# Negatives found by a minimum per tile instead of a mask, and row sums and last normalisations moved, in a two-layer graph kernel

## The chip, the cores and the metric

One core of one Trainium2 chip. The metric is the device time of one execution in microseconds; a kernel's time is the median of its runs.

## What is computed

Two graph layers over 2048 nodes with 128 features, one adjacency matrix for both. Cut to what matters:

```python
# layer 0: GRU on (adj without diagonal) @ x, plus a GRU on a 3-head attention
hp = (adj > 0) @ (x @ W[h]);  hm = (adj < 0) @ (x @ W[h])
e_plus  = leaky_relu(concat([hp, hm], 1) @ a[h]);  e_minus = leaky_relu(concat([hm, hp], 1) @ a[h])
att = where(adj > 0, e_plus[None, :], NEG_INF); att = where(adj < 0, e_minus[None, :], att)
edge_support += (softmax(att, axis=1) * adj) @ (x @ W[h])          # mean over the heads
x = layernorm(x + diag * edge_output + diag * node_output)
# layer 1: normalised adjacency times a projection
A = adj + I;  r = rowsum(A) ** -0.5
x = layernorm(x + (r[:, None] * A * r[None, :]) @ (x @ W1.T + b1))
```

The adjacency of the inputs has no negative entry, so `e_minus` never decides. The kernel doesn't know that ahead: it finds out on the chip, and branches to `fast()` where there is none and the scores span less than a bound, and to `general()` otherwise.

## The kernel before

The adjacency is 16 MB in f32, cut into 16 tiles of 128 rows (1 MB). `ring` holds 8 tiles in SBUF. SyncE (SP) issues all large loads in one fixed order, each behind a semaphore that says its slot is free.

*First stage.* For each tile `jb` of the transposed adjacency `block_prepared` on VectorE (from line 1157) zeroes the diagonal (L1162, multiplication by `offdiag`) and writes `neg`, the mask of entries below zero in bf16, in two buffers (L1165). ScalarE writes `sign`, which is kept whole in fp8 (L758). TensorE multiplies tiles in pairs: `block_sums` (L1859) three f32 products of 512 columns a tile, each of two passes, then `block_masks` four narrow products with `sign` (L1866) and four with `neg` (L1870) a tile, in four strips of 32 columns at once. All eight go into one bank, whose rows hold the scores and in row 0 of each strip the count of negatives, for which `uneg` has a column of ones. The last increments `mask_mm_done`, on which VectorE waits for `neg`'s buffers and SP for the ring's slots. ScalarE also sums four tiles of the untransposed adjacency between the signs (L754).

*Between the stages.* `first_sums` on TensorE (L1918) takes the last 512 columns from four square loads; between its parts `columns` turns the scores, and VectorE finds extremes, bounds and `neg_flag`. `early_sums(0, 3)` on ScalarE sums three more tiles ahead of the table's exponential (L785), which VectorE splits in three (L1231) for `level_denominators` (L1978, 192 narrow products). Then come the gates of the edge GRU (`edge_gates`, `edge_out`, L798), the other row sums, and the logarithm of the denominators: `log_guess` and `log_better` on VectorE, `log_exp` on ScalarE (L849). The logarithms are written to memory and read back as rows. In ScalarE's order `sums_tile(12)` and `sums_tile(13)` stand ahead of `edge_out(1, "R")` and `log_exp(0)`.

SP issues eight loads for `early_sums` ahead of its branch, the last four each behind an earlier sum; the loads for tiles 12 to 15 are issued in its `fast()`, behind further sums. On SP `general()` stands first in the program and `fast()` in the Else.

*The loop.* 64 blocks (4 chunks of 512 columns, 16 tiles): three depths on VectorE (L1402) and ScalarE (L836), one exponential (L843), one multiplication with the adjacency (L1419), three products (L2007). The node GRU and the first layernorm of a chunk run beside the next chunk, and `conv` (L2059), the product of layer 1, beside the last chunk and behind it.

*The tail.* The output leaves TensorE in five `PIECES` of 4, 4, 4, 2, 2 tiles. A piece is copied by ScalarE (L950), turned (L1966), scaled and added by VectorE (L1587), and its statistics are taken (L1373). Three `GROUPS` of tiles, (0, 8), (8, 12), (12, 16), then get moments (L1379 to L1390), a power on POOL (L660) and a shift (`shift_piece`, L1366). ScalarE normalises 14 of the 16 tiles (`shifted`, L814), all of them behind its copy of the last piece, VectorE the last two (L1600). SP stores a group once its tiles are normalised.

Of the kernel before, what the change touches and what calls it, by code (L numbers as in the profile page):

```python
# [7 lines left out]
P = 128  # L8
N = 2048
HEADS = 3  # L10
NB = N // P
# [106 lines left out]
GROUPS = [(0, 8), (8, 12), (12, 16)]  # L118
SHIFT_BEHIND = [2, 4]
# [14 lines left out]
def position(j):  # L134

    return TPC * (j % TPC) + j // TPC
# [62 lines left out]
def build(nc, t):  # L199
    with ExitStack() as ctx:  # L200
# [53 lines left out]
        nmin1 = sb("nmin1", [P, 1])  # L254
        neg_count = sb("neg_count", [1, 1])
# [42 lines left out]
        def early(first, words):  # L298
# [51 lines left out]
            column_mm column_scaled column_ready extreme extreme_mm bound term_step term_exp terms_ready flag_step flagged  # L350
# [55 lines left out]
        def _(sp):  # L406
# [123 lines left out]
            def general():  # L530
                sp.wait_ge(S["minus_out"], NC)
# [194 lines left out]
        def _(act):  # L726
# [55 lines left out]
            early_sums(0, 3)  # L782
# [34 lines left out]
            def fast():  # L817
# [86 lines left out]
                edge_candidate(1)  # L904
                edge_out(2)
# [41 lines left out]
                for n, (first, last) in enumerate(PIECES):  # L947
# [4 lines left out]
                for n, (first, last) in enumerate(GROUPS):  # L952
                    act.wait_ge(S["fin_shift"], n + 1)
                    for i in range(first, min(last, NB - VECTOR_TILES)):
                        shifted(i)

            def general():
# [127 lines left out]
                early_sums(3, 8)  # L1085
# [4 lines left out]
                act.wait_ge(S["edge_vec"], EDGE_OPS * NC)  # L1090
                for k in range(RING, SLOTS):
                    act.wait_ge(loads[k], 16 * SQUARE_LOADS)
# [31 lines left out]
        def _(dve):  # L1124
# [14 lines left out]
            def split_projections():  # L1139
# [3 lines left out]
                dve.wait_ge(S["zeroed"], 3)  # L1143
                V.memset(uneg[:, :, 0:1], 1.0).then_inc(S["zeroed"], 1)
                dve.wait_ge(S["u_split"], 1)
                for s in range(2):
                    V.tensor_tensor(uw[:, :, 3 * s:3 * s + 3], uf[:, :, 0:3], uf[:, :, 3:6],
                                    ALU.add).then_inc(S["u_split"], 1)
                split(uf, upos, 0, 3)
                split(uw, uneg, SPLIT, 3 + SPLIT - 1)  # L1150
# [6 lines left out]
            def block_prepared(jb):  # L1157
# [6 lines left out]
                need(dve, S["mask_mm_done"], jb - 1)  # L1164
                V.tensor_scalar(neg[:, jb % 2, :], ring[:, k, :], 0.0, None, ALU.is_lt).then_inc(S["neg_ready"], 1)  # L1165
# [18 lines left out]
            V.tensor_reduce(extremes[:, 2 * HEADS:KINDS], column_scores[:, :, 2 * HEADS:KINDS].rearrange("p b r -> p r b"),  # L1184
                            AX_X, ALU.max).then_inc(S["column_ready"], 1)
# [1128 lines left out]
```

## Time and profile before

| | us |
|---|---|
| median of 3 runs | 391.79 (389.96 to 394.06) |
| profiled execution | 387.95 |
| its span | 386.1 |

| engine | busy us | share of the span |
|---|---|---|
| TensorE (PE) | 366.1 | 95% |
| ScalarE (ACT) | 277.3 | 72% |
| VectorE (DVE) | 249.4 | 65% |
| POOL | 25.2 | 7% |

The span runs from the first to the last recorded work of one profiled execution; the 1.85 us between it and that execution's time lie around it. The busy shares are means over stages with different limits. The 16 transfer engines moved 76.63 MB, most of it in the first 110 us. The granted clock of TensorE has a mean of 0.991 of full speed.

### The profile page before, as it was taken

To read this page: it belongs to the slowest core of one execution; us is meant where nothing else is said; L and a number is where in the kernel's file an instruction comes from. 1 tells how busy PE (TensorE), PEld (TensorE's weight loads), DVE (VectorE), ACT (ScalarE), POOL (GpSimd) and SP (SyncE) were. 2 spreads that over 40 slices of the span, in tenths; PEclk is the share of its full clock that TensorE was granted. 3 is DMA by queue.
4 is the path that set the end of the run, shared out by engine and by line. 5 is a ranking of instruction groups with operands and counts; after the bars stand their busy time and mean duration, and the time that the engine had idled before them with its cause. 6 is when DMAs were issued, how large, how long until landed. Compare 5 with 4: busy or idle time off the path is not lost.

```text
span 386.1 us, 3695 instructions
## 1 busy us (share of the span) xinstructions
PE 366.1 (95%) x1236; PEld 169.1 (44%) x1236; DVE 249.4 (65%) x468; ACT 277.3 (72%) x338; POOL 25.2 (7%) x31
## 2 busy tenths in 40 slices
PE   7999999999978998999999899999999999999990
PEld 2543434444533433444444444444444454455460
DVE  0353535036258999977899989999794755473153
ACT  3685698259678999899999999999996651401115
POOL 1000000100000003000000500004000001001021
PEclk9999999999999999999999999999999999999996
DMA  7999999999764022241455622232002339453004
GB/s 246 377 414 420 422 385 339 399 415 413 322 231 163 4 107 109 109 182 52 178 217 217 226 107 103 109 137 109 0 2 109 138 147 382 205 217 109 0 2 115
DMA packets 24686, 76.63 MB, mean 198 GB/s; under 512 B 2977, under 2 KB 8786, under 8 KB 18514
## 3 DMA queue, kind: packets, MB, share of 16 engines
q1 hardware_dynamic: 23362, 75.68, 50.9%
q10 hardware_dynamic: 1296, 0.63, 0.7%
q8 instruction: 12, 0.20, 0.2%
q14 instruction: 16, 0.13, 0.1%
HBM read 75.22 MB, written 1.07 MB: 198 GB/s over the span
## 4 chain that ended last, share of the span: by engine, by line
PE 47%; ACT 25%; DVE 9%; DMA 9%; issue 7%; ACTq 1%; DVEq 0%
PE ps L2059 14%; ACT arena L843 11%; PE ps L1859 11%; PE ps L2007 11%; ACT arena L836 10%; DMA ring<-in_adj 9%; DVE arena L1419 4%; PE ps L1881 3%; DVE arena L1402 2%; PE ps L2022 1%; ACT arena L814 1%; PE ps L2024 1%; PE ps L1866 1%; ACTq L730 1%; ACT arena L754 1%
## 5 line engine op out<-in xcount | busy, mean ns | idle before, releaser
L2007 PE MATMUL ps<-arena 128*128 128x512 f32 x384 | 170.9, 595 | 5.0 <-DVE arena L1419 5.0
L1419 DVE TENSOR_TENSOR arena<-arena,ring 128x1536 f32<-128x1536 f32 x64 | 112.4, 1757 | 9.2 <-ACT arena L843 9.1
L2007 PEld LDWEIGHTS ps<-arena 128*128 128x128 f32 x384 | 71.6, 190 | 96.6 <-issue 80.5
L843 ACT ACTIVATE arena<-arena 128x1536 f32<-128x1536 f32 x64 | 94.7, 1480 | 6.5 <-DVE arena L1402 2.9
L836 ACT ACTIVATE arena<-arena,neg_depth 128x512 f32<-128x512 f32 x116 | 77.2, 708 | 9.1 <-PE ps L2007 9.1
L2059 PE MATMUL ps<-ring,supT 128*128 128x512 f32 (+1 forms) x160 | 58.1, 507 | 0.0
L1402 DVE TENSOR_SCALAR arena<-arena,neg_depth 128x512 f32<-128x512 f32 x76 | 36.4, 493 | 11.2 <-PE ps L2007 11.2
L1859 PE MATMUL ps<-ring,x_nat 128*128 128x512 f32 x96 | 43.2, 600 | 0.0
L2059 PEld LDWEIGHTS ps<-ring,supT 128*128 128x128 f32 x160 | 29.9, 190 | 24.7 <-issue 23.4
L758 ACT ACTIVATE arena<-ring 128x2048 fp8e4<-128x2048 f32 x16 | 29.8, 1900 | 10.1 <-DVE ring L1162 10.1
L1165 DVE TENSOR_SCALAR arena<-ring 128x2048 bf16<-128x2048 f32 x16 | 19.6, 1227 | 20.2 <-PE ps L1870 19.9
L754 ACT ACTIVATE arena<-ring 128x2048 bf16<-128x2048 f32 x12 | 22.9, 1908 | 9.2 <-DMA ring<-in_adj 9.1
L1859 PEld LDWEIGHTS ps<-ring,x_nat 128*128 128x128 f32 x96 | 17.7, 190 | 22.4 <-issue 21.9
L655 POOL TENSOR_TENSOR powers<-powers,minus_half 128x8 f32<-128x8 f32 x4 | 9.4, 2362 | 177.3 <-DVE powers L1344 177.3
L950 ACT ACTIVATE arena<-ps 128x512 f32<-128x512 f32 (+1 forms) x5 | 2.6, 512 | 23.9 <-PE ps L2059 23.9
L640 POOL TENSOR_TENSOR ring<-ring,offdiag 128x128 f32<-128x128 f32 x16 | 10.3, 672 | 139.2 <-DMA ring<-in_adjT 139.2
L1162 DVE TENSOR_TENSOR ring<-ring,offdiag 128x128 f32<-128x128 f32 x16 | 4.6, 287 | 17.0 <-DMA ring<-in_adjT 17.0
L1918 PE MATMUL ps<-ring,x_nat 128*128 128x512 f32 x32 | 14.6, 601 | 0.4 <-POOL ring L640 0.4
L1587 DVE SCALAR_TENSOR_TENSOR arena<-ps,r_all,nsT 128x128 f32<-128x128 f32 x16 | 4.6, 345 | 15.3 <-PE ps L1966 15.3
L885 ACT ACTIVATE x1s<-l1b,r_chunk 128x128 f32<-128x128 f32 x16 | 5.1, 388 | 11.8 <-DVE r_chunk L1351 11.8
L1881 PE MATMUL ps<-gatW,xT 128*128 128x384 f32 x32 | 12.2, 506 | 1.4 <-DMA xT<-in_xT 0.9
L798 ACT ACTIVATE g_h<-ps,bhh 128x512 f32<-128x512 f32 x8 | 5.4, 675 | 10.5 <-PE ps L2024 10.4
(160 smaller groups left out, 290.4 us busy)
## 6 DMA issues: line engine op xcount, KB each, us to landing
ring<-in_adjT SPq DMA_DIRECT2D x48, 1024.0 KB, 7.0
ring<-in_adj SPq DMA_DIRECT2D x16, 1024.0 KB, 9.3
arena<-lse_rows SPq DMA_DIRECT2D x4, 768.0 KB, 6.2
xT<-in_xT SPq DMA_DIRECT2D x4, 256.0 KB, 5.4
arena<-in_diag_row SPq DMA_DIRECT2D x4, 256.0 KB, 6.3
x_nat<-in_x SPq DMA_DIRECT2D x1, 768.0 KB, 14.1
out<-arena SPq DMA_DIRECT2D x1, 512.0 KB, 4.0
x_nat<-in_x SPq DMA_DIRECT2D x1, 256.0 KB, 8.4
```

Source lines behind the costliest of these rows:

```text
L754: return nc.scalar.activation(out, ring[:, slot, :], ACT.Copy, accum_out=rowsum[:, bass.ds(i, 1)])
L758: nc.scalar.activation(sign[:, jb, :], ring[:, row_slot(jb), :], ACT.Sign, saturate=False).then_inc(S["sign_ready"], 1)
L836: last = nc.scalar.activation(weights[:, j % ESLOT, h, :], lse_row[:, c % 2, h, :], ACT.Relu, bias=row_depth[:, column:column + 1])
L843: nc.scalar.activation(weights[:, b % ESLOT, :, :], weights[:, b % ESLOT, :, :], ACT.Exp, scale=-1.0).then_inc(S["exp_block"], 1)
L1165: V.tensor_scalar(neg[:, jb % 2, :], ring[:, k, :], 0.0, None, ALU.is_lt).then_inc(S["neg_ready"], 1)
L1402: last = V.tensor_scalar(weights[:, j % ESLOT, h, :], lse_row[:, c % 2, h, :], row_depth[:, column:column + 1], 0.0, ALU.add, ALU.max)
L1419: V.tensor_tensor(weights[:, e, :, :], weights[:, e, :, :], adj_block.unsqueeze(1).broadcast_to([P, HEADS, BANK]), ALU.mult).then_inc(S["w ...
L1859: mm(ps[:, c, :], x_nat[:, jb, :], ring[:, row_slot(jb), c * BANK:(c + 1) * BANK], start=jb == 0, stop=jb == NB - 1, skip_group_check=True)
L1881: mm(bank, xT[:, j * P:(j + 1) * P], gatW[:, :, :].rearrange("p h f -> p (h f)"), start=True, stop=True).then_inc(S["gat_mm"], 1)
L1918: last = mm(ps[:, 0, :], x_nat[:, j, :], ring[:, RING + g, b * BANK:(b + 1) * BANK], start=j == 0, stop=j == NB - 1, skip_group_check=True)
L2007: last = mm(ps[:, acc_bank(c), :], gat_x[:, j, h, :], weights[:, j % ESLOT, h, :], start=j == 0 and h == 0, stop=j == NB - 1 and h == HEAD ...
L2059: return mm(conv_bank(n), gmat[:, jb, :], ring[:, slot, first * P:last * P], start=jb == 0, stop=stop, skip_group_check=True)
```

## The change

Four things. The mask `neg` and its products leave the common path: VectorE takes instead the minimum of each tile (`low`), then the minimum of these (`lowest`), and compares it with zero for the flag. The strips of the negative side, with new loads of the 16 tiles, move to the general path. One sum moves from ahead of the table's exponential to behind the edge gates, and tile 13's sum from ahead of the first logarithm step to ahead of `edge_out(2)`. The last normalisations get four groups instead of three and are spread between ScalarE's copies.

```diff
-GROUPS = [(0, 8), (8, 12), (12, 16)]
-SHIFT_BEHIND = [2, 4]
+GROUPS = [(0, 4), (4, 8), (8, 12), (12, 16)]
+SHIFT_BEHIND = {1: 2, 2: 4}
...
-            early_sums(0, 3)
+            early_sums(0, 2)
...
                 edge_out(0, "RHI")
-                early_sums(3, 5)
+                early_sums(2, 4)
                 edge_candidate(0)
                 edge_out(0, "Z")
-                early_sums(5, 8)
+                early_sums(4, 8)
                 sums_tile(12)
-                sums_tile(13)
                 edge_out(1, "R")
                 log_exp(0)
...
                 edge_candidate(1)
+                sums_tile(13)
                 edge_out(2)
...
-                for n, (first, last) in enumerate(PIECES):
+                def piece_out(n):
+
+                    first, last = PIECES[n]
                     act.wait_ge(S["conv_out"], n + 1)
                     bank = CONV_BANKS[n] if n < NC else 0
                     nc.scalar.activation(outT[:, first * P:last * P], ps[:, bank, 0:(last - first) * P],
                                          ACT.Copy).then_inc(S["outT_done"], 1)
-                for n, (first, last) in enumerate(GROUPS):
+
+                def group_shifted(n, first, last):
+
                     act.wait_ge(S["fin_shift"], n + 1)
-                    for i in range(first, min(last, NB - VECTOR_TILES)):
+                    for i in range(first, last):
                         shifted(i)
+
+                piece_out(0)
+                piece_out(1)
+                group_shifted(0, 0, 4)
+                piece_out(2)
+                piece_out(3)
+                group_shifted(1, 4, 6)
+                piece_out(4)
+                group_shifted(1, 6, 8)
+                group_shifted(2, 8, 12)
+                group_shifted(3, 12, NB - VECTOR_TILES)
...
-                V.memset(uneg[:, :, 0:1], 1.0).then_inc(S["zeroed"], 1)
...
                 split(uf, upos, 0, 3)
-                split(uw, uneg, SPLIT, 3 + SPLIT - 1)
...
-                need(dve, S["mask_mm_done"], jb - 1)
-                V.tensor_scalar(neg[:, jb % 2, :], ring[:, k, :], 0.0, None, ALU.is_lt).then_inc(S["neg_ready"], 1)
+                V.tensor_reduce(low[:, jb:jb + 1], ring[:, k, :], AX_X, ALU.min).then_inc(S["neg_ready"], 1)
...
+            dve.wait_ge(S["neg_ready"], NB)
+            V.tensor_reduce(lowest[:, :], low[:, :], AX_X, ALU.min).then_inc(S["low_ready"], 1)
...
-            V.tensor_reduce(extremes[:, 2 * HEADS:KINDS], column_scores[:, :, 2 * HEADS:KINDS].rearrange("p b r -> p r b"),
-                            AX_X, ALU.max).then_inc(S["column_ready"], 1)
+            dve.wait_ge(S["low_ready"], 1)
+            V.tensor_scalar(extremes[:, 2 * HEADS:KINDS], lowest[:, :], 0.0, None, ALU.is_lt).then_inc(S["column_ready"], 1)
...
                 for n, (first, last) in enumerate(PIECES):
+                    if n == 1:
+                        shift_piece(0, *GROUPS[0])
                     dve.wait_ge(S["out_tr"], n + 1)
...
                 pe.wait_ge(S["sign_ready"], jb + 1)
-                for c in range(NC):
-                    mm(ps[STRIP * c:STRIP * (c + 1), ROW_BANK, :], upos[:, position(jb), :],
-                       sign[:, jb, c * BANK:(c + 1) * BANK], start=jb == 0, stop=False, skip_group_check=True)
                 pe.wait_ge(S["neg_ready"], jb + 1)
                 for c in range(NC):
-                    last = mm(ps[STRIP * c:STRIP * (c + 1), ROW_BANK, :], uneg[:, position(jb), :],
-                              neg[:, jb % 2, c * BANK:(c + 1) * BANK], start=False, stop=jb == NB - 1,
+                    last = mm(ps[STRIP * c:STRIP * (c + 1), ROW_BANK, :], upos[:, position(jb), :],
+                              sign[:, jb, c * BANK:(c + 1) * BANK], start=jb == 0, stop=jb == NB - 1,
                               skip_group_check=True)
                 last.then_inc(S["mask_mm_done"], 1)
```

The rest of the diff is the general path: on SP 16 more loads ahead of the others, on VectorE the second split, the diagonal and the mask of each tile, on TensorE the products with `neg` into another bank and `columns` a second time.

## Rows read from the trace of the kernel before

**Rows 1.** The page: busy shares by engine, and the transfer engines in 40 slices.
```profile
PE 366.1 (95%) x1236; PEld 169.1 (44%) x1236; DVE 249.4 (65%) x468; ACT 277.3 (72%) x338; POOL 25.2 (7%) x31
...
DMA  7999999999764022241455622232002339453004
```

**Rows 2.** Chain of waits that ended last: start us, us, what.
```profile
69.76 15.70 DMA ring<-in_adj
...
99.10 7.14 DMA ring<-in_adj
...
118.43 0.80 DVE arena L1402 x2
```

**Rows 3.** Groups by shape: line, engine, operation, shapes, count, busy us, mean ns, idle.
```profile
L1165 DVE TENSOR_SCALAR arena<-ring 128x2048 bf16<-128x2048 f32 x16 | 19.6, 1227 | 20.2 <-PE ps L1870 19.9
...
L1870 PE MATMUL ps<-arena 128*32 128x512 bf16 x64 | 6.2, 379 | 0.0
...
L1162 DVE TENSOR_TENSOR ring<-ring,offdiag 128x128 f32<-128x128 f32 x16 | 4.6, 287 | 17.0 <-DMA ring<-in_adjT 17.0
...
L1193 DVE TENSOR_REDUCE tops<-ps 7x1 f32<-7x128 f32 x1 | 0.3, 279 | 2.5 <-PE ps L1951 2.5
...
L1188 DVE TENSOR_REDUCE extremes<-scol 128x3 f32<-128x48 f32 x1 | 0.2, 239 | 0.0
...
L1184 DVE TENSOR_REDUCE extremes<-ps 128x1 f32<-128x16 f32 x1 | 0.2, 165 | 0.0
...
L1205 DVE TENSOR_REDUCE wide<-spans 1x1 f32<-1x3 f32 x1 | 0.1, 145 | 0.0
```

**Rows 4.** Timeline of the first stage (start us, us), then busy by stretch.
```profile
51.10 5.42 PE L1859 MATMUL ps<-ring,x_nat 128*128 128x512 f32 x12
57.43 5.42 PE L1859 MATMUL ps<-ring,x_nat 128*128 128x512 f32 x12
62.78 0.40 PE L1866 MATMUL ps<-arena 128*32 128x512 fp8e4 x4
63.00 0.39 PE L1870 MATMUL ps<-arena 128*32 128x512 bf16 x4
...
56.20 0.29 DVE L1162 TENSOR_TENSOR ring<-ring,offdiag 128x128 f32<-128x128 f32 x1 [2.64 <-DMA ring<-in_adjT]
...
57.11 0.80 SPq L408 DMA_DIRECT2D ring<-in_adjT  x2
...
70.05 1.70 POOL L640 TENSOR_TENSOR ring<-ring,offdiag 128x128 f32<-128x128 f32 x4 [57.13 <-DMA ring<-in_adjT]
...
57.00:60.00 3.00, 3.00 (x18) 1.25 (x8) 1.93 (x3) 3.00 (x4) 0.00 (x0) 1.00 0.77 259
```

The last row's columns are the stretch, its length, the busy time of PE, PEld, DVE, ACT and POOL with their counts, the granted clock, the share of the transfer engines and GB/s.

**Rows 5.** Timeline from the fourth early sum to the loop.
```profile
90.16 1.92 ACT L754 ACTIVATE arena<-ring 128x2048 bf16<-128x2048 f32 x1
91.69 10.54 PE L1978 MATMUL ps<-arena,supT 128*32 128x512 fp8e4 x192 [0.47 <-DVE supT L1231]
92.20 0.33 SPq L408 DMA_DIRECT2D ring<-in_adj  x1
98.70 0.34 SPq L408 DMA_DIRECT2D ring<-in_adj  x1
103.55 1.91 ACT L754 ACTIVATE arena<-ring 128x2048 bf16<-128x2048 f32 x1 [1.59 <-DMA ring<-in_adj]
108.74 0.23 ACT L849 ACTIVATE exp_cols<-log_cols 128x48 f32<-128x48 f32 x1
114.78 0.69 ACT L798 ACTIVATE g_i<-ps,bih 128x512 f32<-128x512 f32 x1 [0.17 <-PE ps L1941]
```

**Rows 6.** Timeline of the tail.
```profile
376.63 0.38 ACT L950 ACTIVATE arena<-ps 128x256 f32<-128x256 f32 x1 [2.43 <-PE ps L2059]
376.91 5.48 ACT L814 ACTIVATE arena<-arena 128x128 f32<-128x128 f32 x14
380.41 0.16 DVE L1366 SCALAR_TENSOR_TENSOR arena<-arena 128x4 f32<-128x4 f32 x1 [1.12 <-POOL arena L660]
```

More of the change, by code:

```diff
@@ L530, in general @@
             def general():
+                for jb in range(NB):
+                    if jb < RING:
+                        sp.wait_ge(S["ns_mm"], 1)
+                    else:
+                        sp.wait_ge(S["minus_mask_mm"], jb - RING + 1)
+                    load(RING + jb % RING, t["adjT"][jb * P:(jb + 1) * P, :])
                 sp.wait_ge(S["minus_out"], NC)
@@ L1084, in general @@
                 first_rows_out()
-                early_sums(3, 8)
+                early_sums(2, 8)
                 act.wait_ge(S["gate_ready"], 1)
@@ L1090, in general @@
                 act.wait_ge(S["edge_vec"], EDGE_OPS * NC)
+                act.wait_ge(S["column_mm"], 2)
+                nc.scalar.activation(scol[:, :, :], column_scores[:, :, 0:2 * HEADS], ACT.Copy,
+                                     scale=ALPHA).then_inc(S["column_scaled"], 1)
                 for k in range(RING, SLOTS):
@@ L1590, in fast @@
                     final_stats(first, last)
-                    for g, (start, end) in enumerate(GROUPS[:-1]):
-                        if SHIFT_BEHIND[g] == n:
-                            shift_piece(g, start, end)
+                    for g, behind in SHIFT_BEHIND.items():
+                        if behind == n:
+                            shift_piece(g, *GROUPS[g])
                     for g, (start, end) in enumerate(GROUPS):
@@ L1786, in general @@
                     edge_mixed(i)
+                split(uw, uneg, SPLIT, 3 + SPLIT - 1)
+                dve.wait_ge(S["early_sum"], len(EARLY_TILES))
+                for jb in range(NB):
+                    k = RING + jb % RING
+                    dve.wait_ge(loads[k], 16 * (SQUARE_LOADS + jb // RING + 1))
+                    d = ring[:, k, jb * P:(jb + 1) * P]
+                    V.tensor_tensor(d, d, offdiag[:, :], ALU.mult).then_inc(S["minus_diag"], 1)
+                    dve.wait_ge(S["minus_diag"], jb + 1)
+                    need(dve, S["minus_mask_mm"], jb - 1)
+                    V.tensor_scalar(neg[:, jb % 2, :], ring[:, k, :], 0.0, None, ALU.is_lt).then_inc(S["minus_mask"], 1)
+                dve.wait_ge(S["minus_mask_mm"], NB)
+                V.tensor_tensor(score_rows, score_rows, ps[:, LEVEL_BANK, :], ALU.add).then_inc(S["minus_added"], 1)
+                dve.wait_ge(S["column_scaled"], 2)
+                V.tensor_tensor(scol[:, :, :], column_scores[:, :, 0:2 * HEADS], scol[:, :, :],
+                                ALU.min).then_inc(S["column_ready"], 1)
                 dve.wait_ge(S["ns_mm"], 1)
@@ L2201, in general @@
                 pe.wait_ge(S["ns_early"], NC)
+                pe.wait_ge(S["upos_ready"], 2 * SPLIT)
+                for jb in range(NB):
+                    pe.wait_ge(S["minus_mask"], jb + 1)
+                    for c in range(NC):
+                        last = mm(ps[STRIP * c:STRIP * (c + 1), LEVEL_BANK, :], uneg[:, position(jb), :],
+                                  neg[:, jb % 2, c * BANK:(c + 1) * BANK], start=jb == 0, stop=jb == NB - 1,
+                                  skip_group_check=True)
+                    last.then_inc(S["minus_mask_mm"], 1)
+                pe.wait_ge(S["minus_added"], 1)
+                columns()
+                pe.wait_ge(S["column_ready"], 3)
                 spread_scores(0)
```

10 lines of the change are left out of this document (6 added, 4 removed).

## The prediction, made before the kernel was run

> **What bounds the kernel now.** I read the page first, then the chain of waits, then the timelines of the two stretches that the diff touches. The page [rows 1] shows TensorE 95% busy over the span of 386.1 us, but that is an average. The chain [rows 2] shows who really decides: from 69.76 us a transfer of adjacency rows, at 99.10 us another, then a row sum on ScalarE, then two depths on VectorE at 118.43 us with which the 64-block loop begins. Between 120 and 262 us the whole chain (not shown) is ScalarE's clamps and exponentials with VectorE's multiplications between them, and from 264 us it is TensorE. So a change ahead of the loop counts only if the start of the loop moves, and it is then carried through; the tail behind TensorE's last product counts by itself.
>
> **The first stage.** Two tiles make a pair: 12 f32 passes, then 16 mask passes. Pairs start at 51.10 and 57.43 us [rows 4]: a period of 6.33 us with no idle time between. The mask passes overlap four at a time: an instruction lasts 379 ns [rows 3], but the four groups of a pair start about 0.215 us apart (62.78, 63.00 and so on, [rows 4]), 0.86 us for the pair. VectorE waits in this stage, for TensorE because `neg` has two buffers, and for transfers from tile 12 on: 2.64 us before the tile at 56.20 [rows 4]. The transfers are nearly saturated: from 57 to 60 us the share falls to 0.77 [rows 4], otherwise it is about 1, as the page shows.
>
> **The change part by part.**
>
> 1. *The mask of negatives goes.* Of 64 mask passes by `sign` and 64 by `neg` the second 64 go, two groups a pair: 8 x 2 x 0.215 = 3.44 us of TensorE. The masks would end at 70.15 - 3.44 = 66.7 us if nothing else bound them.
>
> 2. *The minimum per tile.* A TENSOR_SCALAR of 1227 ns becomes a TENSOR_REDUCE over 2048 elements. No row has that shape. From below: 128 elements take 279 ns and 16 take 165, both from PSUM, 1.02 ns an element, so 0.15 + 2048 x 1.02 = 2.2 us. From above: the row of 48 elements strided by head takes 239 ns and a reduction of 3 elements 145, 2.1 ns an element, so 4.4 us. I take 2.3, since the contiguous row is the nearer form [rows 3]. With the 0.29 us of the diagonal a tile costs VectorE 2.6 us against TensorE's 2.95 (5.9 a pair after part 1), and the wait for `neg`'s buffer is gone. VectorE reaches tile 2 at about 20.9 us (21.60 before, less 0.7 for the half of the splits that goes), so by its own pace it ends tile 15 at 20.9 + 14 x 2.6 = 57.3. The transfers come later than that: the added 1.1 us a tile is hidden behind TensorE and the transfers. Uncovered it would cost 16 x 1.1 = 17.6 us. The Trainium skill speaks against this edit: "VectorE: DVE Perf Modes", section "The perf-mode tier table", gives the reduction only the 1x mode where the scalar operation has 2x in f32, 1227 ns at 2048 elements, and its rules section calls it the slowest operation, to be kept off the hot path. The trace agrees with the 1227 ns. For a 1x operation on two tensors the page has 2293 ns, so an estimate by it is the value taken here, and the sum stays.
>
> 3. *What the transfers leave of it.* SP issues tiles 14 and 15 at 57.11 us behind masks of the pair before [rows 4]; the gap there (1 - 0.77 of 3 us, and the start of it, some 1.2 us at most) is all that earlier masks can fill. Tile 12 still lands at about 56.1, where TensorE would want it at 57.43 - 6 x 0.43 = 54.9. So pair 6 starts near 56.4; ScalarE, which has four row sums of 2.1 us between signs here and can't run them before their rows land, ends the sign of tile 13 at about 62.1; pair 7 runs to 67.8 and its masks to 68.2, 1.9 us earlier. The first square lands at 70.05 [rows 4] less 1.2 = 68.85, and TensorE's `first_sums` starts at 69.3 instead of 70.56. From here -1.2 us is the working value (bounds 0 and -3.4).
>
> 4. *Two row sums moved.* `early_sums(0, 2)` instead of `(0, 3)` ahead of the table's exponential. The exponential (87.39 before) can start at max(second sum 85.0 - 1.2, VectorE's second term step 85.2 - 1.2) = 84.0, and the terms are ready some 3.4 us behind its end, 88.2. TensorE's edge gates end at 91.2 - 1.2 = 90.0, so the levels start there and not at 91.69 [rows 5]: -1.7 us for the denominators. The price lies on ScalarE. The third sum now stands behind g_i, which waits for TensorE: gates start 84.7, g_i is read at 88.2 to 88.9, then sums three and four end at 91.0 and 93.1. Before, the fourth (at 90.16, [rows 5]) ended at 92.15, and SP's load issued at 92.20 waited for it. So that load comes 0.95 us later. SP then branches to `fast`, and its next issue is at 98.70, 6.5 us later [rows 5], although the fifth sum, for which it waits, ended at 94.3. I keep the 6.5 us: issue at 99.6. "Runtime: NRT & Kernel Launch", section "Instruction fetch mechanics", of the Trainium skill says that a taken branch out of the fetched window has its target fetched by DMA; the 6.5 us fit, and by that rule the delay could shrink where the transfers drain earlier.
>
> 5. *The thirteenth sum off the logarithm's way.* Tile 12 landed 4.8 us behind its issue (98.70 to 103.55, [rows 5]); now 104.5, sum until 106.5, g_r until 107.1, and the logarithm's first exponential at 107.15 instead of 108.74: -1.6 us. The sum of tile 13 (2.1 us) now stands between `edge_candidate(1)` and `edge_out(2)`, still ahead of the loop: candidate 1 ends at 112.9 - 1.6 = 111.3, the sum at 113.3, three gates of 0.6 at 115.2 (g_i ended at 115.47 before, [rows 5]), VectorE's two operations and the tanh follow as before, and the depths start at 118.0 instead of 118.43. The waits for TensorE that stood there (0.22, 0.17, 1.03 us) absorb part. So the loop starts 0.4 us earlier. The row transfer for the loop isn't late: it was issued at 113.04 and used at 117.61, and now goes out 1.6 us sooner. Queued behind ScalarE's wait are the gates 2, for which VectorE's candidate and the first depths wait; that is counted.
>
> 6. *The last normalisations.* Behind the last copy of a piece (376.63) ScalarE had 14 shifts, 376.91 to 382.39 [rows 6]. Now the group (0, 4) is done in the idle time behind piece 1 (TensorE gives a copy only every 5.6 us there) and tiles 4, 5 between 375.4 and 376.3, after VectorE's first shift (375.21 in the timeline) and before the copy at 376.63. Eight remain: 6 and 7 at 377.0, 8 to 11 from 378.65 (their shift is there at 378.6), and 12, 13 from 380.6, because the last group's shift is still made at 380.41 to 380.57 [rows 6]. They end at 381.45: -0.95 us, not the 6 x 0.39 = 2.3 us of the shifts removed. The five VectorE operations and the POOL power of a fourth group (about 1.7 us) lie in the wait for piece 1; the extra store leaves early. Without that cover they would cost those 1.7 us.
>
> 7. The dropped splits, the general path's code and SP's extra branch length cost nothing on the fast path by this trace, except through the fetch of part 4.
>
> **Sum:** -0.4 - 0.95 = -1.35 us. Of the profiled execution that is a span of 386.1 - 1.35 = 384.8, with the 1.85 us around it 386.6 instead of 387.95. That execution is 1.0% below the median of the runs (391.79), so the ratio 0.9965 gives 390.4 us.
>
> **The rivals.**
>
> *A. The front's gain comes through.* SP's fetch shortens as the transfers drain, or the gates on ScalarE don't wait: tile 12 then lands by 102, the logarithm starts at 105 (its guess is ready at 105.7 - 1.7 = 104.0), and with ScalarE's list of 10.9 us behind it (9.7 before, 2.1 more, less 0.9 of waits) the depths start at 115.9. -2.5 to -3.4 with -0.95: 387.6 to 388.4, and under 387.9 at its end. For it: 1.4 us of waits behind edge gates; against: the load of the row behind SP's branch. Chance 0.25.
>
> *B. Nothing arrives.* The third sum delays SP by more, the logarithm gains under 1.2 us, and the tail alone remains or is eaten by the ordering of stores: 391 to 392. Chance 0.13.
>
> *C. Slower: the reduction becomes the bound.* At the upper price, 4.4 + 0.29 = 4.7 us a tile, VectorE ends at 20.9 + 14 x 4.7 = 86.7 and the masks at about 87, 17 us late: 408 us. It decides from 20.9 + 14(p + 0.29) > 68, p = 3.1 us, and is over 1% from about 3.5. Against it stands the contiguous row. Chance 0.04.
>
> *D. Slower by the branch.* SP's issue slips by over 4.5 us more, as the general code that it jumps over is longer: the loop starts late by the same. 395.5 to 397. Chance 0.03.
>
> **Chances.** The forecast has 0.55. About 1% (3.9 us) is what a measurement of this kernel can tell from no change. Faster by over 1% comes from half of A: 0.12. Slower from C and D: 0.07. Within: 0.81. The range reaches to A's end and beyond B by the spread of the three runs: 387.0 to 393.5.
>
> **What would show it.** In the profile after: pairs 5.9 us apart until tile 12, with waits for a transfer from there; the reductions near 2.3 us; the levels' start near 90.0; SP's first issue of `fast` near 99.6; the first depths near 118.0; and eight shifts behind the last copy, the last ending 4.8 us behind the copy's start (5.8 before). I am wrong if the reduction is over 3 us, if SP's issue behind the branch moves by over 1 us from 99.6, or if the depths start before 117.

## The result and the profile after

| | before | after |
|---|---|---|
| median, us | 390.14 (15 runs, 388.35 to 394.06) | 387.73 (15 runs, 384.95 to 390.9) |
| ratio, 95% interval | | 0.9917 [0.9888, 0.9946] |
| profiled execution, us | 387.95 | 388.14 |
| its span, us | 386.1 | 386.2 |

The kernel is 0.83% faster where 0.35% was forecast: the sign was right and 387.73 us lies in the range, but the gain is more than twice the one worked out. The ratio leaves out slow runs, here one of 390.9 us, and is not the quotient of the two medians, which is 0.9938 (2.4 us). The two profiled executions show none of the gain: their spans are equal within 0.1 us. So the difference can't be read from this pair alone, and much of what follows is about why.

The page of the changed kernel, which answers to [rows 1]:

```profile
PE 366.3 (95%) x1172; PEld 168.2 (44%) x1172; DVE 266.1 (69%) x469; ACT 278.2 (72%) x338; POOL 25.6 (7%) x32
...
PEclk9999998999989999999999999999999999999997
...
DMA  8999999997674022241565533333002339563003
...
L1901 PE MATMUL ps<-ring,x_nat 128*128 128x512 f32 x96 | 44.8, 618 | 2.2 <-DVE ring L1186 2.2
...
L1188 DVE TENSOR_REDUCE low<-ring 128x1 f32<-128x2048 f32 x16 | 36.6, 2286 | 0.5
```

The 64 products with `neg` are gone (1236 less 64 is 1172). VectorE does 16.7 us more, all of it the longer operation: 36.6 us for 16 minima against 19.6 for 16 masks [rows 3]. A minimum lasts 2286 ns.

The chain of waits, which answers to [rows 2]:

```profile
31.06 5.35 PE ps L1901 x12
36.96 5.35 PE ps L1901 x12
42.85 5.35 PE ps L1901 x12
48.57 7.90 DMA ring<-in_adjT
56.84 7.03 PE ps L1901 x12
64.41 5.35 PE ps L1901 x12
...
95.17 4.96 issue
100.13 5.04 DMA ring<-in_adj
...
111.14 3.11 PE ps L1982 x4
```

Pairs are 5.9 us apart, as forecast, until a transfer holds them at 48.57. But the pair behind it took 7.03 us and not 5.35, and the four products of the edge gates at 111.14 were slow too (3.11 us in this view, 3.28 in the timeline below, where 1.88 is usual). The timeline of the first stage and its busy time by stretch (stretch, length, busy time of PE, PEld, DVE, ACT and POOL with counts, granted clock, share of the transfer engines, GB/s) show why:

```profile
56.49 0.29 DVE L1186 TENSOR_TENSOR ring<-ring,offdiag 128x128 f32<-128x128 f32 x1 [9.70 <-DMA ring<-in_adjT]
56.84 7.03 PE L1901 MATMUL ps<-ring,x_nat 128*128 128x512 f32 x12 [2.20 <-DVE ring L1186]
...
56.00:57.00 1.00, 0.16 (x1) 0.16 (x1) 0.47 (x2) 0.18 (x1) 0.00 (x0) 0.85 1.03 426
57.00:58.00 1.00, 1.00 (x2) 0.48 (x3) 1.00 (x1) 1.00 (x1) 0.00 (x0) 0.50 1.04 434
```

TensorE waited 2.20 us for tile 12. During the wait the granted clock fell from 1.00 to 0.50 (2.4 to 1.2 GHz), and the pair ran at half speed until 60.1 us. That is 1.7 us of the front's gain gone. "TensorE: Matmul & The Clock Gate", section "What's actually happening", of the Trainium skill says that the throttled state is the default and activity releases it; these rows agree, the 7.03 us beside the 5.35 being the price of one fall.

The timeline from `first_sums` to the loop, which answers to [rows 5]:

```profile
70.23 3.70 PE L1957 MATMUL ps<-ring,x_nat 128*128 128x512 f32 x8
...
91.89 1.91 ACT L762 ACTIVATE arena<-ring 128x2048 bf16<-128x2048 f32 x1
93.92 0.33 SPq L410 DMA_DIRECT2D ring<-in_adj  x1
100.13 3.39 SPq L410 DMA_DIRECT2D ring<-in_adj  x4
105.24 1.91 ACT L762 ACTIVATE arena<-ring 128x2048 bf16<-128x2048 f32 x1 [2.07 <-DMA ring<-in_adj]
107.71 0.23 ACT L857 ACTIVATE exp_cols<-log_cols 128x48 f32<-128x48 f32 x1
109.95 0.29 PE L2037 MATMUL ps<-ident,fix_cols 128*48 128x128 f32 x1 [2.23 <-DVE fix_cols L1477]
110.98 3.28 PE L1982 MATMUL ps<-xT,whh 128*128 128x512 f32 x4
111.79 1.89 ACT L762 ACTIVATE arena<-ring 128x2048 bf16<-128x2048 f32 x1
119.02 1.67 DVE L1427 TENSOR_SCALAR arena<-arena,neg_depth 128x512 f32<-128x512 f32 x4
```

SP's load behind the fourth sum goes out at 93.92 (92.20 before) and its first one in `fast` at 100.13 (98.70 before). TensorE waits 2.23 us for the logarithms that it has to turn, and the clock falls again (0.50 from 111.3 to 114.7 us): the gates behind the wait run at half speed, and ScalarE and then VectorE wait for them. The loop starts at 119.02 us.

The tail, which answers to [rows 6]:

```profile
377.31 0.38 ACT L960 ACTIVATE arena<-ps 128x256 f32<-128x256 f32 x1 [0.36 <-PE ps L2098]
377.58 0.87 ACT L822 ACTIVATE arena<-arena 128x128 f32<-128x128 f32 x2
379.32 1.65 ACT L822 ACTIVATE arena<-arena 128x128 f32<-128x128 f32 x4 [0.87 <-DVE arena L1391]
381.27 0.88 ACT L822 ACTIVATE arena<-arena 128x128 f32<-128x128 f32 x2 [0.31 <-DVE arena L1391]
```

Eight normalisations stand behind the last copy, and the last ends at 382.15, 4.84 us behind the copy's start, where it was 5.8.

### The profile page after: what moved, and what is told of

It is laid out like the page before. It is cut to its first block, busy times and chain, and to the rows that moved or that the text cites. A ratio compares the mean times of both kernels' runs of the same rounds, so it can differ in the third digit from the quotient of the medians.

```text
span 386.2 us, 3574 instructions
## 1 busy us (share of the span) xinstructions
PE 366.3 (95%) x1172; PEld 168.2 (44%) x1172; DVE 266.1 (69%) x469; ACT 278.2 (72%) x338; POOL 25.6 (7%) x32
## 4 chain that ended last, share of the span: by engine, by line
PE 49%; ACT 25%; DVE 10%; issue 9%; DMA 3%; ACTq 1%; POOLq 0%; SPq 0%; POOL 0%; DVEq 0%
PE ps L2098 13%; ACT arena L851 11%; PE ps L2046 11%; PE ps L1901 10%; ACT arena L844 10%; DVE arena L1444 4%; PE ps L1957 4%; PE ps L1920 3%; DVE arena L1427 2%; DMA ring<-in_adjT 2%; ACT arena L762 2%; PE ps L1982 1%; PE ps L2061 1%; PE ps L2063 1%; DMA ring<-in_adj 1%
## 5 line engine op out<-in xcount | busy, mean ns | idle before, releaser
L1901 PE MATMUL ps<-ring,x_nat 128*128 128x512 f32 x96 | 44.8, 618 | 2.2 <-DVE ring L1186 2.2
L1188 DVE TENSOR_REDUCE low<-ring 128x1 f32<-128x2048 f32 x16 | 36.6, 2286 | 0.5
L1957 PE MATMUL ps<-ring,x_nat 128*128 128x512 f32 x32 | 14.6, 602 | 0.0
L1982 PE MATMUL ps<-xT,whh 128*128 128x512 f32 x24 | 13.2, 659 | 0.0
```

The costliest lines, as they stand in the source:

```text
L1188: V.tensor_reduce(low[:, jb:jb + 1], ring[:, k, :], AX_X, ALU.min).then_inc(S["neg_ready"], 1)
L1901: mm(ps[:, c, :], x_nat[:, jb, :], ring[:, row_slot(jb), c * BANK:(c + 1) * BANK], start=jb == 0, stop=jb == NB - 1, skip_group_check=True)
L1957: last = mm(ps[:, 0, :], x_nat[:, j, :], ring[:, RING + g, b * BANK:(b + 1) * BANK], start=j == 0, stop=j == NB - 1, skip_group_check=True)
L1982: last = mm(bank, whh[:, 0, columns], xT[:, cols], start=g == "H", stop=True)
```

## The experiments

Two distances hardly change over the 17 traces: from the first depths to the last copy it is 258.3 to 258.4 us, and from the end of the load's issue behind the fourth sum to SP's first issue in `fast` 5.3 to 6.5 us. So a trace is told by a few times: when `first_sums` starts, when those two loads go out, how long TensorE waits ahead of turning the logarithms, and when the depths start. The quotient of two medians differs from the ratio given by up to 0.4%, so a smaller difference between two ratios shows nothing by itself.

### The kernel before once more, and its parts one by one

`before_again` is the kernel before, unchanged.

> The kernel before once more, for the spread and for a second trace. The executions of before lie between 388.35 and 394.06 us with a median of 390.14, and the one profiled has 387.95, below all of them. Theory 1 (the profiled execution kept TensorE's clock in the gap of 2.4 us ahead of the gates of chunk 2, and others don't): a ratio of 1.000 within 0.003, a time near 390, and in the new trace a stretch at the granted clock 0.5 between 109 and 118 us, which makes the first depths 0.5 to 2 us later than 118.35. Theory 2 (the spread comes from the transfers): no such stretch, and the landings of the early sums' rows move by 1 us or more.

Measured: 0.9982 [0.9946, 1.0019], so it is the same kernel by time, as it should be. Its profiled execution took 392.4 us and its span 390.6, 4.5 us more than the one that the forecast was read from. Its timeline and its busy time by stretch:

```profile
105.01 1.91 ACT L754 ACTIVATE arena<-ring 128x2048 bf16<-128x2048 f32 x1 [3.59 <-DMA ring<-in_adj]
112.16 0.41 PE L1998 MATMUL ps<-ident,fix_cols 128*48 128x128 f32 x1 [3.62 <-DVE fix_cols L1452]
114.10 3.62 PE L1943 MATMUL ps<-xT,whh 128*128 128x512 f32 x4
122.36 1.67 DVE L1402 TENSOR_SCALAR arena<-arena,neg_depth 128x512 f32<-128x512 f32 x4
...
110.00:111.00 1.00, 0.00 (x0) 0.00 (x0) 0.71 (x4) 0.73 (x3) 0.00 (x0) 1.00 0.24 90
112.00:113.00 1.00, 0.84 (x2) 0.57 (x3) 0.96 (x3) 0.40 (x2) 0.00 (x0) 0.50 0.00 0
116.00:117.00 1.00, 1.00 (x3) 0.48 (x2) 0.34 (x1) 0.69 (x1) 0.00 (x0) 0.50 1.05 375
```

The same order of work, but ScalarE waits 3.59 us for tile 12 (1.59 in [rows 5]), TensorE 3.62 us for the logarithms, the clock falls for 6.8 us, and four gates last 3.62 us. The depths start at 122.36 us, not 118.35. In the trace that the forecast used TensorE waited 2.40 us at this place, and the clock stayed at 1.00. The runs tell how common each is. Of 87 executions of the kernel before, taken beside the experiments (five more, all above 393.3 us and at 0.986 or less, are left out), 25 had a mean clock of 0.990 or more, with a median of 389.5 us; 44 had 0.985 to 0.989, with 391.4; 18 had less, with 392.8. The execution that was profiled, 387.95 us at 0.991, is of the fastest kind, less than a third of all, 1.5 us under the median of that kind, and below every one of the 15 runs of before beside the changed kernel.

`front_only` has only the minimum in place of the mask. `sums_only` has only the moved sums, `tail_only` only the last normalisations. In the order of the three, the core of each:

```diff
-                need(dve, S["mask_mm_done"], jb - 1)
-                V.tensor_scalar(neg[:, jb % 2, :], ring[:, k, :], 0.0, None, ALU.is_lt).then_inc(S["neg_ready"], 1)
+                V.tensor_reduce(low[:, jb:jb + 1], ring[:, k, :], AX_X, ALU.min).then_inc(S["neg_ready"], 1)
```

```diff
-            early_sums(0, 3)
+            early_sums(0, 2)
...
-                sums_tile(13)
                 edge_out(1, "R")
...
                 edge_candidate(1)
+                sums_tile(13)
```

```diff
-GROUPS = [(0, 8), (8, 12), (12, 16)]
+GROUPS = [(0, 4), (4, 8), (8, 12), (12, 16)]
```

> Only the mask of negatives is replaced by the minimum per tile; the sums and the tail are as before. My prediction's step: masks end 1.9 us earlier, first_sums 1.2 us earlier, loop start less than 0.4 us earlier: ratio 0.998 to 1.000. Theory 1 (TensorE's wait for tile 12, 2.2 us, takes its clock to half for some 3 us, which gives back 1.7 us): masks end near 70.3, as before, and pair 6 takes 7.0 instead of 5.35 us; ratio 0.999 to 1.001. Rival: the front carries most of the measured gain of 0.8%, ratio 0.993 to 0.996, with the loop starting 1.5 us earlier or more.

> Only the two row sums are moved. My prediction's step: the third sum behind the gates delays SP's branch, the thirteenth leaves the logarithm's way but stands ahead of gate 2: the loop starts 0.3 us earlier at most, ratio 0.999 to 1.001. Rival (the thirteenth sum in the slack pays more in an ordinary execution than in the profiled one, because there ScalarE waits longer there): ratio 0.995 to 0.997 and first depths 1 to 2 us earlier than in before_again.

> Only the four groups and the spread normalisations. My prediction's step: the last normalisation ends 4.8 us behind the start of the last copy instead of 5.8, so -0.95 us, ratio 0.9975. Rival (all six shifts that leave the end count, 6 x 0.39): -2.3 us, ratio 0.994. Rival (the stores' issues close the gap again): ratio 1.000.

| kernel | ratio | `first_sums` | loads issued | TensorE's wait | depths | last copy | span |
|---|---|---|---|---|---|---|---|
| before [rows 5] | | 70.56 | 92.20, 98.70 | 2.40, clock kept | 118.35 | 376.63 | 386.1 |
| before_again | 0.9982 | 70.53 | 92.16, 98.57 | 3.62, fell 6.8 us | 122.36 | 380.64 | 390.6 |
| front_only | 0.9985 [0.9957, 1.0013] | 70.94 | 92.53, 98.33 | 3.08, fell 3.4 | 120.57 | 378.86 | 388.9 |
| sums_only | 0.9968 [0.993, 1.0006] | 70.56 | 94.25, 100.55 | 2.10, fell 3.4 | 119.21 | 377.49 | 387.2 |
| tail_only | 0.9960 [0.9927, 0.9993] | 70.72 | 92.36, 98.70 | 2.54, clock kept | 118.64 | 376.92 | 385.9 |

The product of the three ratios is 0.9913, near the 0.9917 of the whole, but each has an interval of 0.3% to either side. Only the tail's excludes no change. In its trace the end comes 8.98 us behind the start of the last copy, 9.47 before. Over all traces it is 9.5 to 10.0 us in the eight kernels with the old tail and 8.1 to 9.0 in the nine with the new one, 1.1 us less in the mean. The front alone brings nothing that can be told: its trace shows the fall that the changed kernel's shows, behind a wait of 2.34 us, and then masks at 70.39 us:

```profile
57.46 7.11 PE L1884 MATMUL ps<-ring,x_nat 128*128 128x512 f32 x12 [2.34 <-DVE ring L1171]
...
70.39 0.61 PE L1892 MATMUL ps<-arena 128*32 128x512 fp8e4 x8
```

### Keeping the clock behind the logarithm

The two theories: the fall of the clock behind TensorE's wait costs time, or it only goes with a late start. `before_busy2` adds nine products of zeros, whose result nothing reads, ahead of the turning of the logarithms, so that TensorE works in its wait. Nothing is left out.

```diff
+            def busy(count, bank):
+                for n in range(count):
+                    mm(ps[:, bank, :], neg[:, 0, BANK:BANK + P], neg[:, 0, 0:BANK], start=True, stop=True,
+                       skip_group_check=True)
...
                 edge_gates(1, "HIZ")
+                busy(9, 1)
                 turn_lse()
```

> The kernel before, with nine bf16 products of zeros (0.21 us each, into a bank that nothing uses then) behind the edge gates of chunk 1, where TensorE waits 2.4 to 3.6 us for the logarithms. Their results are not used. Theory 1 (the wait lets the granted clock fall to 0.5 in most executions, the gates of chunk 2 then run at half rate and the first depths come 1.7 to 4 us late, which is the part of the gain that I missed): no stretch at 0.5 between 108 and 120 us, first depths near 118.4 in the trace, a median of 388.3, ratio 0.993 to 0.995. Rival (the clock is a bystander; the spread comes from the transfers behind SP's branch): ratio 0.998 to 1.001.

Measured: 0.9949 [0.9915, 0.9984]. Of its 12 executions one has a mean clock under 0.990, where of before 62 in 87 have: a mean doesn't show the place of a fall, but this edit touches one place only, so most falls of before lie there. The timeline (one of the nine products has no record):

```profile
107.77 1.89 PE L1887 MATMUL ps<-arena 128*128 128x512 bf16 x8
...
112.00 0.29 PE L2004 MATMUL ps<-ident,fix_cols 128*48 128x128 f32 x1 [2.34 <-DVE fix_cols L1452]
...
113.04 1.88 PE L1949 MATMUL ps<-xT,whh 128*128 128x512 f32 x4
```

The logarithms come at 112.00 us, about as late as in `before_again`, but four gates last 1.88 us and not 3.62, and the depths start at 119.38. So the fall costs by itself: about 0.5% of the kernel, 2 us, over the executions of before (interval 0.2 to 0.9%). The same nine products were put into the changed kernel (`after_busy2`), ten of them ahead of the seventh pair (`after_busy1`), and both (`after_busy12`); `front_busy1` is `front_only` with the ten:

```diff
             for jb in range(0, NB, 2):
+                if jb == 12:
+                    busy(10, EXTREME_BANK)
                 block_sums(jb)
```

> The changed kernel with the same nine products in the same place. Theory 1, second half (the thirteenth row sum stands in the same slack in which the slow gates run, so the changed kernel hardly feels the fall): it gains 0.3 us at most over the changed kernel, ratio 0.990 to 0.992, and against before_busy2 only the 1.35 us that I had forecast remain, 0.9965. Rival (the changed kernel loses as much by the fall as the one before): ratio 0.985 to 0.987.

> The changed kernel with ten such products ahead of tile 12's, where TensorE waits 2.2 us for a transfer and its clock then falls: pair 6 took 7.03 instead of 5.35 us in the trace. Theory 1 (the fall there gives back what the masks saved): pair 6 takes 5.4 us, the masks end near 68.4 instead of 70.3, and first_sums starts when the first square lands, 68.3 to 69.5. Whether that reaches the end is open: if SP's branch behind the fourth early sum sets the loop's start, the ratio stays 0.990 to 0.992; if TensorE's chain does, it is 0.986 to 0.988.

> The changed kernel with both sets of products. Theory 1: no fall of the clock before 380 us, ratio 0.989 to 0.991 and a narrower spread than that of the changed kernel (384.95 to 390.9). If the front is what SP's branch hides, it is no faster than after_busy2. Rival (front and gates add up): 0.984 to 0.987.

> The mask's replacement alone, with the ten products of zeros ahead of tile 12. front_only gave 0.9985, with pair 6 slowed from 5.35 to 7.1 us by the fall of the clock. Theory: the fall takes back what the front gains, since the loop's start follows the edge gates through the fourth sum and SP's branch; without it first_sums starts 1 to 1.5 us earlier than before's 70.56, and the ratio is 0.994 to 0.997. Rival (ScalarE's sums and SP's branch hide the front in any case): 0.998 to 1.000.

| kernel | ratio | median | `first_sums` | first load in `fast` | depths | span |
|---|---|---|---|---|---|---|
| after | 0.9917 [0.9888, 0.9946] | 387.73 | 70.23 | 100.13 | 119.02 | 386.2 |
| after_busy2 | 0.9863 [0.9827, 0.9900] | 387.94 | 70.87 | 102.49 | 120.41 | 387.4 |
| after_busy1 | 0.9840 [0.9804, 0.9876] | 386.81 | 71.78 | 101.75 | 120.38 | 387.6 |
| after_busy12 | 0.9852 [0.9811, 0.9893] | 386.60 | 69.20 | 98.89 | 116.79 | 383.7 |
| front_busy1 | 0.9948 [0.9915, 0.9980] | 389.51 | 68.87 | 96.95 | 119.11 | 387.4 |

The ratios of all three busy forms of the changed kernel lie below its own, but the intervals of `after_busy2` and `after_busy12` still meet it, and the median of `after_busy2` is no lower. Whether the products help the changed kernel stays open, and the three don't order among themselves: the intervals are 0.7 to 0.8% wide. In both traces with the nine products the clock stays through the logarithms and the gates, and the depths follow the store of the logarithms by 7.69 us and not 8.45. No fall at all, as was expected of `after_busy12`, did not come true: the clock falls at 122.6 us, inside the loop. The traces of `after_busy1` and `after_busy2` are later than the changed kernel's, because each shows the slowest of its six executions (389.38 and 389.19 us; the other five have 386.25 to 387.59 and 386.74 to 388.52): in both TensorE waits some 1.75 us ahead of `first_sums` for a square that lands late. `front_busy1` is cleaner:

```profile
57.01 5.42 PE L1884 MATMUL ps<-ring,x_nat 128*128 128x512 f32 x12
...
68.32 0.62 PE L1892 MATMUL ps<-arena 128*32 128x512 fp8e4 x8
68.87 3.70 PE L1948 MATMUL ps<-ring,x_nat 128*128 128x512 f32 x8
```

With TensorE kept at work ahead of tile 12 the pair lasts 5.42 us, the masks come at 68.32 (70.39 without) and `first_sums` at 68.87: 1.7 us before the kernel before, which is what part 3 of the prediction wanted and a little more. The front is then worth 0.5% instead of 0.15% by the two ratios, whose intervals overlap. In its trace the clock still falls behind the wait for the logarithms (3.35 us), and the depths start at 119.11.

### The two moved sums, each alone

`s13_only` moves only tile 13's sum; `s2_only` makes only the change from (0, 3), (3, 5), (5, 8) to (0, 2), (2, 4), (4, 8).

```diff
                 sums_tile(12)
-                sums_tile(13)
                 edge_out(1, "R")
...
                 edge_candidate(1)
+                sums_tile(13)
                 edge_out(2)
```

```diff
-            early_sums(0, 3)
+            early_sums(0, 2)
...
-                early_sums(3, 5)
+                early_sums(2, 4)
...
-                early_sums(5, 8)
+                early_sums(4, 8)
```

> The kernel before, with the row sum of tile 13 alone moved behind edge_candidate(1). Theory: it takes 2.1 us and a wait for a transfer off the logarithms' way (their store goes out 2.5 to 3 us earlier) and pays 1.7 us of it back where the clock doesn't fall, less where it does: -1.0 us without a fall and -2.5 with one, ratio 0.993 to 0.996. Rival (the slack is full and the sum only changes places): ratio 0.999 to 1.001.

> The kernel before, with the third row sum alone moved behind the edge gates. Theory: the fourth sum ends 1.7 us later, and SP's branch, which took 5.5 to 6.2 us behind the load that waits for it in all ten traces, starts 1.7 us later; tile 12 and 13 land so much later, the logarithms and the loop too: ratio 1.003 to 1.005. Rival (the levels' denominators, 0.5 us earlier, set the logarithm): ratio 0.998 to 1.000.

Measured: 0.9879 [0.9833, 0.9924] for tile 13 alone, 1.0028 [0.9994, 1.0062] for the other. Timeline of `s13_only`, then that of `s2_only`:

```profile
109.06 0.29 PE L1998 MATMUL ps<-ident,fix_cols 128*48 128x128 f32 x1 [0.53 <-DVE fix_cols L1452]
110.09 1.88 PE L1943 MATMUL ps<-xT,whh 128*128 128x512 f32 x4
110.90 1.89 ACT L754 ACTIVATE arena<-ring 128x2048 bf16<-128x2048 f32 x1
...
117.37 1.67 DVE L1402 TENSOR_SCALAR arena<-arena,neg_depth 128x512 f32<-128x512 f32 x4
```

```profile
93.91 0.33 SPq L408 DMA_DIRECT2D ring<-in_adj  x1
...
112.72 0.41 PE L1998 MATMUL ps<-ident,fix_cols 128*48 128x128 f32 x1 [5.01 <-DVE fix_cols L1452]
114.66 3.62 PE L1943 MATMUL ps<-xT,whh 128*128 128x512 f32 x4
...
123.02 1.67 DVE L1402 TENSOR_SCALAR arena<-arena,neg_depth 128x512 f32<-128x512 f32 x4
```

One line of the change is worth as much as the whole, or more: its median is 387.27 us where the changed kernel beside it has 387.79 (`after_again`, below), and the intervals overlap. With tile 13's sum out of the way TensorE waits 0.53 us instead of 2.40 to 3.62, the clock stays, and the loop starts at 117.37. The other line makes SP's load later (93.91 against 92.20), tile 12 lands later, TensorE waits 5.01 us, and the clock is low for 6.8 us. Together, in `sums_only`, the later tile spends what the moved sum has won: the wait is 2.10 us, and the clock fell in that trace too.

So the changed kernel should gain by taking that line back, which `after_s2back` does; `after_s2back_busy1` adds the ten products ahead of the seventh pair, and the two `again` kernels are repeats.

```diff
-            early_sums(0, 2)
+            early_sums(0, 3)
...
-                early_sums(2, 4)
+                early_sums(3, 5)
...
-                early_sums(4, 8)
+                early_sums(5, 8)
```

> The changed kernel once more, beside the three below. Ratio 0.988 to 0.994, as measured. In the trace the fall of the clock stands again behind TensorE's wait for tile 12 and behind its wait for the logarithms; the first depths follow the store of the logarithms by 8.1 to 8.5 us, with a fall or without, where the kernel before has 6.75 without one and 8.45 to 9.5 with one.

> The changed kernel with the third row sum back ahead of the table's exponential. Theory: SP's first load behind its branch goes out at 98.5 us instead of 100.1, the store of the logarithms 1.5 us earlier and the loop with it: ratio to before 0.984 to 0.988, faster than the changed kernel. Rival (the denominators are the next bound at once): the gain over the changed kernel is under 0.5 us, ratio 0.990 to 0.992.

> The changed kernel with the third sum back in its place, once more, since the six executions of its first comparison are few. Ratio 0.982 to 0.986; no wait of TensorE above 1 us ahead of the gates of chunk 2 and no fall of the clock there; loop starts at 115 to 116.5 us.

> The changed kernel with the third sum back in its place and the ten products ahead of tile 12. Theory: pair 6 keeps its 5.4 us and the loop starts up to 1 us earlier than without the products in executions where the clock would fall there: ratio 0.979 to 0.983. Rival (transfers set first_sums, so nothing is won): equal to after_s2back_again within 0.1%.

| kernel | ratio | median | `first_sums` | first load in `fast` | TensorE's wait | depths |
|---|---|---|---|---|---|---|
| after_again | 0.9905 [0.9871, 0.9939] | 387.79 | 69.93 | 99.97 | 2.13, fell 3.4 | 118.60 |
| after_s2back | 0.9824 [0.9775, 0.9874] | 384.34 | 69.40 | 97.44 | none shown, kept | 115.33 |
| after_s2back_again | 0.9824 [0.9768, 0.9880] | 384.78 | 70.66 | 97.85 | none shown, kept | 116.02 |
| after_s2back_busy1 | 0.9818 [0.9771, 0.9864] | 384.42 | 69.03 | 97.06 | none shown, kept | 115.08 |

Timeline of `after_s2back`:

```profile
97.44 0.81 SPq L410 DMA_DIRECT2D ring<-in_adj  x2
102.31 1.91 ACT L762 ACTIVATE arena<-ring 128x2048 bf16<-128x2048 f32 x1 [2.05 <-DMA ring<-in_adj]
107.22 0.27 PE L2037 MATMUL ps<-ident,fix_cols 128*48 128x128 f32 x1
115.33 1.67 DVE L1427 TENSOR_SCALAR arena<-arena,neg_depth 128x512 f32<-128x512 f32 x4
```

It is 1.76% faster than before, twice what the change brings, and with its repeat and the form with busy products, which add nothing that can be told, the best version tried. Against the trace of the changed kernel the depths start 3.69 us earlier: 2.69 us from SP's load and 0.95 us behind the logarithms, since the clock stays. Of the 2.69 us 0.83 are an earlier start of `first_sums`, which the edit doesn't touch: in this execution the clock stayed ahead of tile 12 too. In `after_s2back_again` it fell there, and the depths still started at 116.02.

## Why the prediction was half right

*Parts 1 and 2, the mask and the minimum: right.* Pairs are 5.9 us apart, and the reduction lasts 2286 ns where 2.3 us was taken. VectorE keeps up, and rival C is out. The estimate by "VectorE: DVE Perf Modes", section "The perf-mode tier table", of the Trainium skill, which takes the 2293 ns of a 1x operation on two tensors, was nearer still.

*Part 3, the front: right to the fall of the clock, then wrong.* TensorE waits for tile 12 and starts the pair behind a diagonal at 56.49 us (56.4 forecast). The step took 5.4 us for pair 6; it lasted 7.03 in the profile after and 7.11 in `front_only`. The last masks began at 69.7 us and not at 67.8, `first_sums` began at 70.23 and not at 69.3, and of the 1.2 us remained 0.3. `front_busy1`, in which TensorE works in the wait, shows the forecast's time or better. In `after_again` the clock stayed through this pair (5.42 us) and the masks were done at 68.8, so the loss isn't in every execution. But `first_sums` gained little by it there, since the square landed late:

```profile
69.93 3.70 PE L1957 MATMUL ps<-ring,x_nat 128*128 128x512 f32 x8 [1.12 <-POOL ring L648]
```

So the clock is one of two things that hold `first_sums` back; the landing of the first square (forecast for 68.85) is the other.

*Part 4, the third sum: right by its own terms.* The levels were to start at 90.0 and did at about 90.8, the 0.9 us that `first_sums` was late. The load behind the fourth sum was to go out 0.95 us later than before, made of 2.15 later and 1.2 earlier; it went 1.72 later, made of 2.05 and 0.33. SP's branch took 6.2 us (6.5 forecast), so its first issue in `fast` came at 100.13, not at 99.6. The forecast had the loss in the sum but not its sequel: taken alone this line is no gain at all (`s2_only`), and taken back in the changed kernel it returns 0.9%.

*Part 5, the thirteenth sum: the step that failed.* The term that stood in the sum as -0.4 us for all that lies ahead of the loop was about -1.8 us by the runs (0.9985 x 0.9968 of 390.8, with neither interval clear of 1), and tile 13's sum alone is worth 4.0 us (medians of 391.27 and 387.27; its ratio is clear of 1). The step set the change against a loop that starts 9.6 us behind the logarithm's exponential, as in [rows 5], with four gates at full clock. Of the six other traces with tile 13's sum in its old place, four lose the clock in TensorE's wait for the logarithms, and in these the distance from the logarithms' store to the depths is 8.2 to 9.6 us instead of 6.75; only `tail_only` and `before_busy2`, with its products, keep it. What the 4.0 us are made of is an estimate: 2.0 us for the fall, by `before_busy2`, and 2.0 us for the sum itself, as the depths start at 117.37 us in `s13_only` and at 119.38 in `before_busy2`, both at full clock. The price of the moved sum was over-sized also: 0.7 to 0.95 us more behind the logarithms (7.44 in `after_s2back_again`, 7.69 in `s13_only`, less 6.75), where 1.2 was forecast. In the changed kernel the third sum's delay spends much of this: its profile has the wait, the fall, and 8.45 us from the store to the depths.

*Part 6, the tail: right.* The last normalisation ends 4.84 us behind the copy's start (4.8 forecast); the 0.95 us is measured by `tail_only` as 0.40% [0.07, 0.73], 1.6 us with 0.95 well inside, and the ends of the spans moved by 1.1 us in the mean of the traces.

*The base.* The profiled execution was 1.0% below the median of the three runs then known (0.6% below that of the 15), and the prediction scaled the gain by a ratio, as if all executions were alike but for a factor. They differ by a mechanism that stands in the stretch that the change touches. By the pair of profiles alone the loop starts 0.67 us later and the tail ends earlier by a like amount: no gain. The gain is against executions that the first profile didn't show. The clock is not all of it. Of the 26 executions of the changed kernel that the ratios count, with its repeat, 13 have a mean clock of 0.990 or more and a median of 387.1 us, 2.4 us under the 389.5 of the kernel before at that clock; the other 13 have 388.1, 3.7 us under the 391.7 of the 62. A second thing sets the first profile apart. The transfer of tile 12 took 4.85 us from its issue there, but 5.4, 5.7, 6.4 and 7.1 us in the four other traces that have the mask and `early_sums(0, 3)` (`tail_only`, `s13_only`, `before_again`, `before_busy2`), and 4.8 to 5.1 us in all twelve that have not. So the forecast was read from an execution that neither lost the clock nor waited long for this tile.

*The rivals.* A, the whole front coming through with the tail, is what the time looks like (387.6 to 388.4 us against 387.73), but not by A's mechanism: SP's issue behind the branch didn't come earlier, and the logarithm started at 107.7 us, not at 105. In `after_s2back` A's times do come: tile 12 at 102.31, the logarithm's exponential at 104.79, the depths at 115.33, where A had 102, 105 and 115.9. B's time doesn't agree with the interval of the ratio. D is out: the branch costs 5.3 to 6.5 us in every trace, 6.17 in the kernel before and 5.88 in the changed one.

## What to carry to other kernels

Ahead of costing an edit, ask whether the profiled execution is a typical one; when its time lies outside the runs, or its clock at one of the higher values among them, a wait that it shows as free may cost in the others. A wait of about two microseconds or more on TensorE ahead of work on the path can have two prices here, its length and the time lost at the low clock behind it, and an edit that shortens the wait can earn both. Measure the lines of a mixed change one at a time: here one line held 1.2% [0.8, 1.7], another cost the changed kernel 0.9% by the medians (387.79 and 384.34), and the best kernel is the change without it.

## What the runs showed of the hardware

The same wait may or may not cost the clock. Ahead of the logarithms TensorE kept a granted clock of 1.00 (2.4 GHz) behind waits of 2.40 us (the kernel before) and 2.54 us (`tail_only`), and lost it, down to 0.50 (1.2 GHz), behind 2.05 us (`after_busy1`), 2.10 us (`sums_only`), 2.13 us (`after_again`) and 2.23 us (the changed kernel). Ahead of tile 12 it kept it behind 2.17 us (`after_again`, `after_s2back`) and lost it behind 2.20 us (the changed kernel), 2.33 us (`after_s2back_again`) and 2.34 us (`front_only`). Even 1.76 us ahead of `first_sums` cost it once (`after_busy2`), and 1.75 us did not (`after_busy1`). It came back after 3.4 us, or after 6.8 us behind waits of 3.62 and 5.01 us. At 0.50 four products of 512 columns took up to 3.62 us against 1.88. What decides in a wait between 1.7 and 2.6 us stays open.

SP needs 5.3 to 6.5 us from the last issue ahead of its branch to the first one behind it, although the sum that this issue waits for had long ended. "Runtime: NRT & Kernel Launch", section "Instruction fetch mechanics", of the Trainium skill has the target of a taken branch outside the fetched pages fetched by DMA; the delay would fit, but no run took it apart. Open also is why the transfer of tile 12 takes up to 7.1 us with the mask and `early_sums(0, 3)`. In four of those five traces the seventh and the eighth sum wait for their transfers too (0.29 to 1.13 us), in the other twelve only the eighth of `sums_only` does (0.26 us); that the loads ahead of tile 12's then end earlier is a guess that no run tests.
